# A fused attention and feed-forward kernel: the down weights' work is spread in another order, and copies, splits and rows of the second half are reordered

### What does this kernel compute?

```python
x = x + cross_attention(layernorm(x), ctx_2048, mask)   # x [4, 512, 512], ctx [4, 1601, 512], 16 heads of 32
#   q = x Wq^T + bq; k = ctx Wk^T + bk; v = ctx Wv^T + bv; scores clipped to +-50 before softmax
#   delta = layernorm(min(max(rs, 0), 0.3) * (softmax(qk/sqrt(32)) v Wo^T + bo)) * gamma + beta
x = x + ffn(layernorm(x))
#   h = fwht(x * SU_ug);  h = silu(h Wgate^T * s) * (h Wup^T * s)        # 512 -> 2048
#   y = fwht(h * SU_dp) Wdown^T * s                                      # 2048 -> 512, s: scales by column
```

### Which lines change?

In the first half, the share that is turned ahead of time becomes share 1 instead of share 0, and batch 1 does share 0 in its first pieces, where batches 2 and 3 do theirs, and share 1 with the products after piece 4. For batches 1 to 3 the third piece's context is split after the second piece's keys (`keys_hi`, `keys_lo`) and not within them, and GpSimd waits for that piece's load before it loads the rows of `x`.

In the second half, unit 1 has PSUM banks of its own; the last batch's transposes are issued in two halves and its rotation after `down(5)`; ScalarE copies the next step's first two gate products between the splits of the present step; the parts of the second pair are split in the order 1, 3, 2, 4; and in the last two steps the row products and their additions come after the last step's products, with `last_held` in a place of its own.

```diff
@@ -388,9 @@
-    def transposes(self, nc, pe, r, b):
+    def transposes(self, nc, pe, r, b, chunks=range(HC)):
         pe.wait_ge(self.xn_done, b * ST + ST)
-        for c in range(HC):
+        for c in chunks:
             if r.held(c) > 0:
@@ -426,7 @@
     PARTS = 4
-    AHEAD = 0
+    AHEAD = 1
     IC = INTER // P
@@ -498,14 @@
         if o >= 2:
-            dve.wait_ge(self.fly, (part - 1) * self.OPS + o // 2 * 2)
+            dve.wait_ge(self.fly, (part - (part > self.AHEAD)) * self.OPS + o // 2 * 2)
         self.operation(nc, o, part, self.fl, self.spare).then_inc(self.fly, 1)
         else:
-            pe.wait_ge(self.fly, part * self.OPS)
+            pe.wait_ge(self.fly, (part + 1 - (part > self.AHEAD)) * self.OPS)
         for i, bank in enumerate(self.banks):
@@ -695,7 @@
     SCALE = 1.0 / float(np.sqrt(HD))
-    TURN = (None, 1, 2, 3)
+    TURN = (None, 0, 2, 3)
     with ExitStack() as stack:
@@ -756,7 @@
                     sp.wait_ge(scores_done, b * PAIRS_B)
-                    sp.wait_ge(down.stored, (TURN[b] + 1) * 32)
+                    sp.wait_ge(down.stored, (max(TURN[b], down.AHEAD) + 1) * 32)
                     sp.dma_start(q[:, :, 0].bitcast(F32), scr["q"][b, :, :, 0]).then_inc(q_in[0], 16)
@@ -836,20 @@
-                    first = TURN[b + 1] if b else down.AHEAD
+                    first = TURN[b + 1]
                     pool.wait_ge(scores_done, (b + 1) * PAIRS_B)
                     chain.load_wo(pool, scr, room, b)
+                    pool.wait_ge(proj.raw_in, ((b + 1) * NP + 3) * 16)
                     chain.load_rows(pool, io, room, b)
                     if b == 0:
-                        down.load(pool, io, scr, TURN[1])
+                        down.load(pool, io, scr, down.AHEAD)
                     chain.store_rows(pool, scr, room, b)
                     if b == 0:
-                        down.store(pool, scr, TURN[1])
+                        down.store(pool, scr, down.AHEAD)
                     chain.store_rotated(pool, scr, room, b)
@@ -883,7 @@
                         act.wait_ge(k_done, (b * NP + p) * HC + c + 1)
-                        if c == 1 and p < NP - 1 and (b or p):
+                        if c == 1 and p < NP - 1 and (p != 1 if b else p):
                             context_hi(b, p + 1)
@@ -979,16 @@
                     if p == 1:
-                        if b == 1:
-                            down.split_hi(nc, act, down.AHEAD)
                         chain.front_hi(nc, act, room, b - 1)
-                    if p == 3 and b > 1:
+                    if p == 3:
                         down.split_hi(nc, act, TURN[b])
                         if b == 1:
-                            down.split_hi(nc, act, TURN[b])
+                            down.split_hi(nc, act, down.AHEAD)
                         chain.butterfly_hi(nc, act, room, b - 1)
                     keys_hi(b, p)
+                    if p == 1:
+                        context_hi(b, 2)
                     if p == 5:
@@ -1134,33 @@
                     if p == 1:
-                        if b == 1:
-                            down.split_lo(nc, dve, down.AHEAD)
                         chain.normalise(nc, dve, room, b - 1)
-                    if p == 3 and b > 1:
+                    if p == 3:
                         down.split_lo(nc, dve, TURN[b])
                         if b == 1:
-                            down.split_lo(nc, dve, TURN[b])
+                            down.split_lo(nc, dve, down.AHEAD)
                         chain.butterfly_lo(nc, dve, room, b - 1)
                     keys_lo(b, p)
-                    if p == 0 and b > 1:
+                    if p == 0:
                         butterflies(b, 0, HC)
                         chain.front_lo(nc, dve, room, b - 1)
-                        if b > 1:
-                            butterflies(b, HC, down.OPS)
+                        proj.split_lo(nc, dve, b, 2)
+                        butterflies(b, HC, down.OPS)
                     if p == 2:
                             chain.add_beta(nc, dve, room, b - 1, j)
-                        if b == 1:
-                            butterflies(b, 0, HC)
                     if p == 3:
                         chain.normed(nc, dve, room, b - 1)
-                        if b == 1:
-                            butterflies(b, HC, down.OPS)
                     if p == 4:
@@ -1264,21 @@
-                    if b == 1 and p == 0:
-                        pe.wait_ge(acc_out, b * HC)
-                        pe.wait_ge(tot_out, b * HC)
-                        down.rotation(nc, pe, down.AHEAD)
+                    if p == 2:
+                        pe.wait_ge(chain.d_done, b * ST)
+                        down.rotation(nc, pe, TURN[b])
                     if b == 1 and p == 4:
                         pe.wait_ge(chain.xT_done, b * HC)
-                        down.rotation(nc, pe, TURN[b])
-                    if b > 1 and p == 2:
-                        pe.wait_ge(chain.d_done, b * ST)
-                        down.rotation(nc, pe, TURN[b])
+                        down.rotation(nc, pe, down.AHEAD)
-                    if b == 1:
-                        pe.wait_ge(down.lo_done, down.PARTS)
                     pe.wait_ge(acc_out, b * HC)
@@ -1304,12 @@
                         if b and p == 4:
-                            if b > 1:
-                                pe.wait_ge(down.lo_done, (TURN[b] + 1) * down.PARTS)
+                            pe.wait_ge(down.lo_done, (TURN[b] + 1) * down.PARTS)
                             chain.transposes(nc, pe, room, b - 1)
                             if b == 1:
-                                pe.wait_ge(down.lo_done, (TURN[b] + 1) * down.PARTS)
+                                pe.wait_ge(down.lo_done, (down.AHEAD + 1) * down.PARTS)
                             chain.split_rotation(nc, pe, room, b - 1)
@@ -1425,7 @@
-    STEPS = 8
+    SPLIT = (1, 3, 2, 4)
@@ -1469,7 @@
     def split_lo(self, nc, dve, n):
-        dve.wait_ge(self.hi_done, n)
+        dve.wait_ge(self.hi_done, self.SPLIT.index(n) + 1)
         nc.vector.tensor_tensor(self.place(n, 1), self.whole(n), self.place(n, 0).bitcast(F32), ALU.subtract).then_inc(self.lo_done, 1)
@@ -1503,7 @@
         hs = [m.at(f"hs{i}", [P, 2, S], work_at + (2 + i) * 2 * S * 4, F32R) for i in range(2)]
-        held, weighed = ([m.at(f"{name}{i}", [P, 2, S], work_at + i * 2 * S * 4, dt) for i in range(HELD)] for name, dt in (("held", F32R), ("weighed", F32)))
+        held, weighed, last_held, last_weighed = ([m.at(f"{name}{i}", [P, 2, S], at + i * 2 * S * 4, dt) for i in range(HELD)] for name, at, dt in (
+            ("held", work_at, F32R), ("weighed", work_at, F32), ("last_held", turned_at, F32R), ("last_weighed", turned_at, F32)))
         ugs, wds, scale = hand.ugs, hand.wds, hand.scale
@@ -1515,7 @@
         xs_in, x1_in = hand.xs_in + m.sems("xs_in", 1), m.sems("x1_in", 2)
-        BESIDE = UN - 2
         assert sums_at <= chain.ob_at
@@ -1523,7 @@
-            return 0 if u <= BESIDE else 1
+            return 1 if u in (1, UN - 1) else 0
+
+        def own_held(n):
+
+            return last_held if n == SU - 1 else held
+
+        def own_weighed(n):
+            return last_weighed if n == SU - 1 else weighed
@@ -1616,7 @@
                         act.wait_ge(chain.xn_done, B * ST)
-                        for n in (2, 3, 4):
+                        for n in Turned.SPLIT[1:]:
                             turned[0].split_hi(nc, act, n)
@@ -1629,17 @@
-                def copies(n, w):
-
-                    act.wait_ge(hf_done, units(n - 1))
+                def copy(n, w, k):
+
+                    product = (1, 5, 6)[k]
+                    act.wait_ge(hf_done, max(UN, units(n - 1, k + 1)))
                     if w == 0:
-                        act.wait_ge(silu_done, units(n))
-                    for k, product in enumerate((1, 5, 6)):
-                        act.wait_ge(part_done, parts(n, w, product))
-                        nc.scalar.activation(kept[k][:], part_banks[w][Sums.BANK[product]][:], ACT.Copy).then_inc(copied, 1)
+                        act.wait_ge(silu_done, units(n, k + 1))
+                    act.wait_ge(part_done, parts(n, w, product))
+                    nc.scalar.activation(kept[k][:], part_banks[w][Sums.BANK[product]][:], ACT.Copy).then_inc(copied, 1)
                 def gate(n):
-                    copies(n, 1)
+                    for k in range(2 if n else 0, 3):
+                        copy(n, 1, k)
                     for k, (src, need, value) in enumerate((
@@ -1648,12 @@
                 def upper(n):
-                    copies(n, 0)
+                    for k in range(3):
+                        copy(n, 0, k)
                     if n == 0:
-                        turned[1].split_hi(nc, act, 4)
+                        for k in (2, 4):
+                            turned[1].split_hi(nc, act, k)
```

(48 more changed lines are left out.)

### What did one profiled run look like?

The page is one execution under the profiler, slowest core; times in us unless marked ns, Lnnn a source line. Parts: engine busy times, 40 slices in busy tenths (PEclk is TensorE's granted clock), DMA queues, the critical chain, the costliest instruction groups (busy, mean ns, idle before and its releaser), DMA issues. The chain is left out here.

```text
span 1507.7 us, 25047 instructions
## 1 busy us (share of the span) xinstructions
PE 1437.7 (95%) x10352; PEld 961.8 (64%) x10352; DVE 1108.9 (74%) x1657; ACT 814.3 (54%) x1018; POOL 89.0 (6%) x128
## 2 busy tenths in 40 slices
PE   6999999999999999999999999999899999999998
PEld 5887333777333678333678333576677777777776
DVE  6953999676799885899785899887655565555654
ACT  4344899424899535899534899524332333323331
POOL 1000000100000100000100000110010010100100
PEclk9999999999999999999999999999999999999999
DMA  8453000633200415100514500452235454355534
GB/s 269 147 192 126 9 10 9 200 125 107 89 17 10 154 55 199 32 16 10 156 56 185 211 16 10 126 223 89 106 140 185 181 189 144 140 189 188 182 140 167
DMA packets 54785, 180.90 MB, mean 120 GB/s; under 512 B 11169, under 2 KB 25761, under 8 KB 42385
## 3 DMA queue, kind: packets, MB, share of 16 engines
q1 hardware_dynamic: 39696, 116.08, 21.4%
q0 software_dynamic: 14976, 63.23, 12.5%
HBM read 111.97 MB, written 67.31 MB: 119 GB/s over the span
## 5 line engine op out<-in xcount | busy, mean ns | idle before, releaser
L943 ACT ACTIVATE cx_probs<-cx_sc,proj_mbias 128x1024 f32<-128x1024 f32 (+1 forms) x416 | 442.6, 1114 | 44.0 <-PE cx_sc L1216 35.9
L1088 DVE TENSOR_SCALAR cx_probs<-cx_probs 128x1024 f32<-128x1024 f32 (+1 forms) x416 | 270.3, 685 | 55.5 <-ACT cx_probs L943 53.9
L1050 DVE TENSOR_TENSOR cx_padd<-cx_probs,cx_probs 128x1024 f32<-128x1024 f32 x192 | 234.0, 1219 | 1.0 <-DVE cx_probs L1088 0.2
L1216 PEld LDWEIGHTS cx_sc<-cx_q,cx_kt 32*128 32x128 f32 (+1 forms) x2496 | 102.8, 182 | 198.0 <-ACT cx_probs L943 181.2
L1229 PE MATMUL cx_acc<-cx_probs,cx_vt 128*32 128x512 f32 (+1 forms) x1664 | 220.7, 603 | 3.7 <-DVE cx_probs L1088 3.7
L1216 PE MATMUL cx_sc<-cx_q,cx_kt 32*128 32x512 f32 (+1 forms) x2496 | 204.7, 430 | 14.8 <-ACT cx_probs L943 11.3
L136 PE MATMUL cx_sc<-proj_wv,proj_cs 128*128 128x512 f32 (+1 forms) x624 | 157.1, 409 | 12.4 <-DVE cx_kt L1035 12.4
L136 PE MATMUL ff_yp<-hand_wds,ff_held 128*128 128x512 f32 x672 | 159.3, 395 | 2.8 <-DVE ff_held L1763 2.8
L136 PE MATMUL cx_sc<-proj_cs,proj_wk 128*128 128x256 f32 (+1 forms) x1152 | 149.9, 290 | 11.4 <-DVE proj_wk L599 11.4
L136 PEld LDWEIGHTS cx_sc<-proj_cs,proj_wk 128*128 128x128 f32 x1152 | 146.2, 191 | 15.5 <-issue 14.5
L136 PEld LDWEIGHTS ff_yp<-hand_wds,ff_held 128*128 128x128 f32 x672 | 126.1, 188 | 33.8 <-issue 3.2
(11 more groups left out here) (280 smaller groups left out, 1770.0 us busy)
## 6 DMA issues: line engine op xcount, KB each, us to landing
ff_x<-scr_x SPq DMA_DIRECT2D x32, 1024.0 KB, 4.9
scr_x<-ff_x SPq DMA_DIRECT2D x28, 1024.0 KB, 4.9
proj_raw<-in_ctxT SPq DMA_DIRECT2D x20, 512.0 KB, 4.9
hand_wds<-scr_wd POOLq DMA_DIRECT2D x7, 1024.0 KB, 9.7
scr_q<-cx_q SPq DMA_DIRECT2D x3, 2048.0 KB, 7.8
cx_wo<-scr_wo POOLq DMA_DIRECT2D x3, 2048.0 KB, 14.9
scr_xs<-cx_xs POOLq DMA_DIRECT2D x3, 2048.0 KB, 7.9
cx_q<-scr_q SPq DMA_DIRECT2D x3, 1536.0 KB, 10.7
```

Source lines behind the costliest of these rows:

```text
L943: nc.scalar.activation(prob(N)[0:r], sc[n % NSC][0:r], ACT.Exp, bias=mbias[0:r, b, t:t + 1], scale=SCALE).then_inc(exp_done, 1)
L1050: nc.vector.tensor_tensor(padd[z][(g * QP + j) % 2][:], prob(2 * i + z)[:], prob(2 * i + 2 + z)[:], ALU.add).then_inc(added[z], 1)
L1088: nc.vector.tensor_scalar(prob(N)[0:r], prob(N)[0:r], LOW, HIGH, ALU.max, ALU.min).then_inc(clip_done, 1)
L1216: last = nc.tensor.matmul(sc[(2 * i + h // 2) % NSC][0:r, h % 2], kt[own, z, c, t * P:t * P + r], q[own, y, c], start=n == 0, stop=n == 2)
```

### What were the times without the change?

| | before |
|---|---|
| median of 3 runs | 1509.26 us (1508.23 to 1511.0) |
| the profiled execution | 1509.63 us |
| its span | 1507.7 us |
| TensorE busy | 1437.7 us (95%) |
| VectorE busy | 1108.9 us (74%) |
| ScalarE busy | 814.3 us (54%) |
| mean granted TensorE clock | 0.985 |
| load of `x1` (1024 KB), median from issue to landing | 4.9 us (32 loads) |

### What was expected?

TensorE was taken as the bound, busy 1437.7 of 1507.7 us, so only its idle 70 us and slow clock could come back. Terms 17 + 11 + 2 = 30 us, less 2 for leftover waits, gave 1481 us, range 1472 to 1491.

### What happened to the run time?

The edit saved 2.3% of the run time.

The changed kernel takes 1475.41 us (median of 4 runs, 1475.09 to 1477.19), against 1509.82 us for the kernel before on the same chips. The ratio is 0.9774, with a 95% interval of 0.9758 to 0.9789, so the change saves 34 us. The profiled execution took 1475.65 us, with a span of 1473.8 us.

What follows compares the result with a forecast made beforehand.

Steps and rivals of the forecast that it cites:

- the first half: Batches: TensorE's five waits for VectorE's key splits, 12.4 us; nearly 12 us of waits and 5 us of clock come back.
- waits left over: Whole kernel: 2 us taken off the summed saving of 30 us for waits that remain.
- Both mechanisms: First half: down weights' butterflies and splits move to later batches' pieces; third piece's split, waiting for its load, follows second's keys.
- the second half's term: Second half: copies delayed by splits cost 8.2 us in 13 waits and 2.0 once more; copies in front save about 11.
- Cutting the transposes in two and moving the rotation behind the last down product: Second half's units: the cut saves 2.9 us, the moved rotation adds a wait of some 1.5 us; 2 us in the sum.
- The overlap of the last two steps' rows: End: hides 2.8 us of TensorE's wait, counted as nothing, since the residual's reload, 4.9 us per 1 MB, lands after the products.
- could end slower, near 1514 us: Strongest way to slower: second batch's butterflies beside the normalisation and the end's reload starve TensorE; chance of slower 0.02.

### Why the prediction came out as it did

The forecast was 1481 us with a range of 1472 to 1491, and 1475.4 us was measured. The direction and the range held, and the saving was under-forecast: 28 us against 34.

The main cause of the saving is that TensorE, which is busy 95% of the time, no longer waits for rounding and subtracting work that stood behind something slower on ScalarE and VectorE. Its idle time fell from 70.0 to 49.0 us and its busy time for the same matmuls from 1437.7 to 1424.8. It has two sources of about equal size: 18.3 us in batches 1 to 3 (10.8, 3.5 and 4.0) and 18.9 us in the second half up to the last step (1.5, 8.5 and 8.9). The new order at the end takes 2.1 us back, and 1.2 us were lost in the stretch before batch 1, where the code is the same. By terms, the forecast of 28 us counted 1.3 too little in the first half and 6.4 too little at the copies, took off 2 for waits left over, counted 2 for the eight units (as 2.9 less 1.5, which is 1.4) where they gave 1.5, and left out the 2.1 and the 1.2. It came within 6 us partly because some of these errors cancel.

- The first half was forecast at 17 us, as 12 us of waits and 5 us of lower clock, and gave 18.3. The waits of batches 1 to 3 were 12.0 us, so the rest, for the most part lower clock, was worth about 6.3. With the shares of the down weights back in their old order, batch 1 took 236.0 us and not 225.0, and the kernel 10.7 us more. With the third piece's split back among the second piece's keys, the kernel took 8.6 us more, of which the timeline shows 5.0 in batches 1 to 3 and 2.4 ahead of them, in code that both share. Both mechanisms were right.
- GpSimd's new wait, which holds the load of the rows of `x` behind the third piece's load, had no term of its own. It did not bring that load in earlier: ScalarE's split of it began 19.0 us after batch 2's first key product before the change and 19.7 us after it. In batch 3 TensorE waited 2.84 us before the change and 1.78 us with this wait kept and the third piece's split moved back, so up to 1.1 us may be its doing. It was not tried alone.
- **The step that missed is the size of the second half's term.** The forecast took 11 us for the waits for copies, listed at 8.2 and 2.0 us, with some clock. The stretches in which they lay gave 17.4 us: 8.9 in the steps and 8.5 ahead of them. Each of the twelve small waits is listed at about 0.45 us, but the period of a step fell by 0.74 us: with the copies behind the splits again the steps took 8.9 us more, and the kernel 11.8 us. The 0.74 us stand in the rows of the kernel before. The six matmuls ahead of a wait and the six behind it start 1.95 us apart, where 1.36 is usual, which is 0.59 and not the 0.42 listed, as a group is drawn to the modelled end of its last matmul. The six behind the wait then take 1.50 us from start to start and not 1.36:

```profile
1460.47 1.53 PE L136 MATMUL ff_gp<-ff_t_t,ff_a 128*128 128x512 f32 x6
1462.42 1.66 PE L136 MATMUL ff_up<-ff_t_t,ff_a 128*128 128x512 f32 x6 [0.42 <-ACT ff_kept L1639]
1463.92 1.54 PE L136 MATMUL ff_up<-ff_xs,ff_a 128*128 128x512 f32 x6
1465.30 1.52 PE L136 MATMUL ff_up<-ff_t_t,ff_a 128*128 128x512 f32 x6
1466.66 1.52 PE L136 MATMUL ff_gp<-ff_xs,ff_a 128*128 128x512 f32 x6
```

  The Trainium skill's page "TensorE: Matmul & The Clock Gate", in Part 2 ("What happens when you issue a matmul"), says that the drain of one matmul overlaps the fill of the next, and that an isolated one cannot hide its drain; by that rule a wait costs more than its idle time, and the traces agree in direction (0.74 us for a listed 0.45). The two large waits, 1.99 and 2.77 us, each had six matmuls of 2.77 and 2.90 us behind them, about twice the 1.52, at the lower clock (0.93 granted over those 50 us).
- An addition of VectorE moved in front of four others belongs to the same term and was not counted by itself. In the kernel before, ScalarE idled 4.82 us for it and did two splits and a copy late. With the copies behind the splits again, only 2.7 of the 8.5 us ahead of the steps came back. Of the other 5.8 us, the traces put 3.7 right behind those late splits (the wait of 1.99 us and the slower matmuls behind it), about 1.5 at a lower clock behind the wait of 2.77 us, and 0.6 at an earlier wait. The addition was not moved alone, so its share is not shown by a run. The new order of those splits, which looked like the cause, gave nothing: in one execution with the old order back the stretch stayed at 33.0 us.
- Cutting the transposes in two and moving the rotation behind the last down product was forecast to save 2.9 us and cost 1.5. The wait of 2.9 us is gone and a new one of 1.4 us is there, so both waits were priced rightly. That the units gained 1.5 us in all is in part luck: three other new waits of 0.5 to 1.1 us were not forecast, and neither was the end of a wait of 1.6 us for the second unit and of a slower stretch behind the 2.9 us. In other executions of the same code the units took 88.5 to 90.3 us, where this one took 90.0 and the kernel before 91.5.
- The overlap of the last two steps' rows was forecast at nothing, as the residual's reload would take over the end. It costs 2.1 us. With the rows apart again the end took 38.4 us and not 40.5, and with the residuals loaded early and the rows overlapped 36.7. The mechanism was right, and its size was off: the reload took 6.3 us from issue to landing, where 4.9 was taken, and from the last addition to the end it was 3.2 us instead of 2.4. The four last additions now follow each other without a gap, so their stores are issued closer together; with the residuals loaded early they are spread again, and this part was 2.5 us. The Trainium skill's page "DMA: Bandwidth & Descriptors", under queues, rings and completion order, says that each DMA engine consumes a ring's descriptors in order. The load and the stores here share one queue, and 8 of the last 16 stores are issued while a load ahead of them is still under way, where it was 4 before; that they land in 4.7 us and not in 2.0 agrees with it. Why the load itself took longer than 4.9 us is not shown.
- That the change could end slower, near 1514 us, because the moved butterflies and the reload at the end starve TensorE, did not come about: the end cost 2.1 us, and in batch 1 VectorE kept TensorE fed through all 70 us looked at.

### What carries over to other kernels?

Where one engine is busy 95% of the time, list its waits, and for each one look at what stood in front of the releasing instruction on its own engine; moving that, with no work removed, took 2.3% off this kernel. Price such a wait by the period of the loop and the length of the matmuls behind it, since the listed idle time was only about 0.45 of 0.74 us here. Where work is put together at the end to hide a wait, follow the buffers as well: the rows could be computed earlier, and their residual could not be loaded earlier until it had a place of its own.

### What did the runs show of the hardware?

- A wait of nearly the same length cost clock in one run and none in another. In batch 2 the 12 matmuls behind a wait of 1.81 us took 4.54 us in the kernel before, and 3.06 us behind a wait of 1.71 us with the third piece's split moved back. TensorE had been busy for 23 us without a listed wait before both. That run was expected to give back 11 us, and this is one reason why it gave less. A wait of 2.78 us in the run with the copies behind the splits cost none either (six matmuls in 1.61 us, granted clock 1.00), where one of 2.77 us in the kernel before had six matmuls of 2.90 us behind it; there, another long wait had ended 14 us earlier.
- The same waits can cost clock in one execution and not in another of the same code. At the first scores of batch 3 TensorE waited 0.89, 1.19 and 1.18 us in the changed kernel, and 0.89, 1.20 and 1.19 us with the residuals loaded early. The 12 matmuls behind the third wait took 1.66 us in the one and 0.97 in the other, and batch 3 took 222.5 and 220.4 us. So 2 us of batch 3's time are chance. The kernel before had the slow matmuls there too (1.56 us), so the 4.0 us saved in batch 3 compare like with like.
- The stretch before batch 1 took between 273.2 and 277.3 us in kernels that run the same code there. Some 3 us of it are there by the second values product (begun at 46.9 to 50.1 us), and the granted clock over the first 40 us was 1.00 in the kernel before, 0.96 in the changed one and 0.91 in the slowest. With this and the noise of batch 3, differences of 1 to 3 us between whole times should be read from the stretch that an edit touches.
